# Four hand-over points of a five-part attention kernel rearranged: LayerNorm statistics, weight rounding, row normalisation and first weight splits

**Profiler page.** How to read it: one execution, slowest core, us unless ns; L and a number is a source line. 1 busy time by engine, 2 the same in 40 slices (tenths; PEclk the granted TensorE clock), 3 DMA queues, 4 the chain that set the end, 5 groups by cost and what they waited for, 6 DMA issues and landing times. The chain is left out here.

```text
span 2005.1 us, 36071 instructions
## 1 busy us (share of the span) xinstructions
PE 1895.3 (95%) x13584; PEld 1530.8 (76%) x13584; DVE 1116.0 (56%) x1961; ACT 1155.8 (58%) x2489; POOL 806.2 (40%) x654
## 2 busy tenths in 40 slices
PE   7999988997989999999999999999999979999997
PEld 5666656776878888888888888888888868755554
DVE  6999997887543333334334333333333365378786
ACT  5888875554226665656565656656565553255452
POOL 1000013554125544545444444444454331255664
PEclk9999999999999999999999999999999999899998
DMA  3010002002023212122232222221210110100000
GB/s 98 26 48 25 25 12 98 24 1 86 1 95 114 83 55 95 54 75 74 75 106 74 74 94 76 74 74 53 95 61 35 43 44 1 35 27 22 17 11 22
DMA packets 34810, 110.36 MB, mean 55 GB/s; under 512 B 3536, under 2 KB 12752, under 8 KB 30032
## 3 DMA queue, kind: packets, MB, share of 16 engines
q1 hardware_dynamic: 34640, 108.05, 15.7%
HBM read 101.75 MB, written 6.29 MB: 54 GB/s over the span
## 5 line engine op out<-in xcount | busy, mean ns | idle before, releaser
L1841 ACT ACTIVATE l_probs<-l_psS,l_peak 128x129 f32<-128x129 f32 x512 | 181.4, 367 | 180.2 <-DVE l_peak L1904 179.6
L1056 POOL TENSOR_TENSOR l_s_sb<-l_s_sb,l_peak 128x1024 f32<-128x1024 f32 x96 | 182.8, 1904 | 156.0 <-DVE l_peak L1158 155.7
L1789 POOL TENSOR_TENSOR l_probs<-l_probs,l_rden 128x512 f32<-128x512 f32 x128 | 133.7, 1044 | 223.0 <-DVE l_rden L1907 222.6
L1934 DVE TENSOR_TENSOR l_v<-l_psW,l_vb 128x512 f32<-128x512 f32 x128 | 88.3, 690 | 174.7 <-PE l_psW L41 174.6
L1774 POOL TENSOR_TENSOR l_w_odd<-stage,l_w_odd 128x1024 fp32r<-128x1024 f32 x48 | 114.3, 2381 | 149.3 <-ACT l_w_odd L1817 149.3
L1900 DVE SCALAR_TENSOR_TENSOR l_attT<-l_psA,l_cols,l_attT 128x512 fp32r<-128x512 f32 x128 | 96.0, 750 | 134.0 <-ACT l_attT L1827 134.0
L1860 ACT ACTIVATE l_probsT<-l_psT 128x512 f32<-128x512 f32 x128 | 79.0, 617 | 155.3 <-PE l_psT L2026 155.3
L392 DVE TENSOR_REDUCE l_peak<-l_psS 128x4 f32<-128x1024 f32 x128 | 156.2, 1220 | 15.4 <-PE l_psS L501 14.3
L2057 PEld LDWEIGHTS l_psA<-l_probsT,l_v 128*128 128x128 f32 x1024 | 126.4, 191 | 38.5 <-ACT l_probsT L1860 35.7
L1150 DVE SCALAR_TENSOR_TENSOR l_s_sb<-l_psS,l_mask 128x1024 f32<-128x1024 f32 x96 | 117.2, 1221 | 69.2 <-PE l_psS L1232 68.5
L2057 PE MATMUL l_psA<-l_probsT,l_v 128*128 128x128 f32 x1024 | 143.8, 283 | 9.9 <-ACT l_probsT L1860 9.4
(11 more groups left out here) (190 smaller groups left out, 4725.3 us busy)
## 6 DMA issues: line engine op xcount, KB each, us to landing
stage<-in_l_qkv SPq DMA_DIRECT2D x32, 1536.0 KB, 6.2
l_cT<-ctxT SPq DMA_DIRECT2D x16, 1024.0 KB, 6.4
l_raw_o<-in_l_o SPq DMA_DIRECT2D x32, 512.0 KB, 3.6
ctxT<-l_cT SPq DMA_DIRECT2D x16, 256.0 KB, 2.0
stage<-in_m_w SPq DMA_DIRECT2D x4, 1024.0 KB, 8.7
l_c_raw<-in_ctx SPq DMA_DIRECT2D x16, 128.0 KB, 2.4
l_vb<-in_l_vrows SPq DMA_DIRECT2D x8, 256.0 KB, 5.1
X<-in_x SPq DMA_DIRECT2D x1, 1792.0 KB, 9.6
```

The source lines that it names most:

```text
L1056: pool.tensor_tensor(s_sb[:, s % RING], s_sb[:, s % RING], peak[:, s % RING].rearrange("p (n a) -> p n a", a=1) .to_broadcast([P, UNIT, P] ...
L1789: pool.tensor_tensor(p, p, rden[:, s % 2].rearrange("p (b a) -> p b a", a=1) .to_broadcast([P, GROUP, P]), ALU.mult).then_inc(normed, 1)
L1841: ins = act.activation(probs[:, s % 2, b], psS[:, b, 0:KEYS], ACT.Exp, bias=peak[:, s % 2, b:b + 1], accum_out=den[:, s % 2, b:b + 1])
```

**Starting point.**

| what | value |
|---|---|
| time, median of 3 runs | 2011.07 us (1999.03 to 2011.36) |
| profiled execution, its own time / its span | 2006.87 us / 2005.1 us |
| TensorE matmuls busy | 1895.3 us (95% of the span) |
| TensorE weight loads busy | 1530.8 us (76%) |
| ScalarE busy | 1155.8 us (58%) |
| VectorE busy | 1116.0 us (56%) |
| GpSimd busy | 806.2 us (40%) |
| granted TensorE clock, mean | 0.984 |
| stretch 262 to 292 us (layer 0, late): TensorE / VectorE busy | 26.47 / 27.25 us |
| stretch 470 to 585 us (first feed-forward part): TensorE busy | 102.09 us of 115 |
| stretch 585 to 605 us (wide part, start): TensorE busy, clock | 15.71 us of 20, 0.74 |
| stretch 605 to 1668 us (wide part): TensorE busy | 1043.85 us of 1063 |

**Task.**

```python
h = layer_norm(x, ln_scale, ln_offset)          # ahead of each attention and feed-forward part
x = x + attention(h, ctx) @ wo + bo
h = layer_norm(x, ln_mlp_scale, ln_mlp_offset)
x = x + gelu(h @ w_fc1 + b_fc1) @ w_fc2 + b_fc2
```

**Change tried.** Layer 0's last steps gather the statistics of the next layer's four rows one per step (119 to 122), aggregate at 123 and normalise one row per step (126 to 129); the turning, rounding and first q projection stand 3 to 4 steps later. The rounding of the next layer's weights goes from ScalarE to GpSimd. Layer 3's first value projection goes from step 0 to step 1. In the feed-forward parts the next group's normalisation comes after activation 0 in place of 1, its remainder after activation 4 in place of 6, and GpSimd's bias addition waits for that remainder. In the wide part the first two weight splits go from steps -3 and -2 to -1 and 0, where step 0 then holds three, and the second layer's value bias is made later within its step.

```diff
--- before.py
+++ after.py
@@ -162,8 +162,8 @@
     opening = {-4: ("c", 0), -3: ("p0", 0), -2: ("p1", 0), -1: ("v", 0), 1: ("p2", 0), 3: ("p3", 0), 7: ("v", 1),
                9: ("c", 1)}
 
-    following_uses = {124: "k0", 126: "t0", 128: "t1", 131: "q0"}
-    NEXT_SPLIT, NEXT_STATS, NEXT_NORM, NEXT_ROUND = 112, 122, 124, 130
+    following_uses = {124: "k0", 130: "t0", 131: "t1", 134: "q0"}
+    NEXT_STATS, NEXT_NORM, NEXT_ROUND = 119, 126, 133
 
     def use_at(t):
 
@@ -324,8 +324,6 @@
                 use(s - 1)
                 if (s + 1) % PAIRS == 0 and 1 <= (s + 1) // PAIRS + 1 < BATCH:
                     split((s + 1) // PAIRS + 1)
-                if s == NEXT_SPLIT:
-                    following.act(act, "split")
                 if s == NEXT_ROUND:
                     following.act(act, "round")
                 u = s - LAG
@@ -414,10 +412,12 @@
                                       rden[:, n % NT].rearrange("p q (i a) -> p q i a", a=1)
                                       .to_broadcast([P, LB, 4, DH]), ALU.mult).then_inc(normed, 1)
                 use(s - 1)
-                if s == NEXT_STATS:
-                    following.dve(dve, "statistics")
-                if s == NEXT_NORM:
-                    following.dve(dve, "normalise")
+                if 0 <= s - NEXT_STATS < GROUP:
+                    following.dve(dve, "gather", s - NEXT_STATS)
+                if s == NEXT_STATS + GROUP:
+                    following.dve(dve, "aggregate")
+                if 0 <= s - NEXT_NORM < GROUP:
+                    following.dve(dve, "normalise", s - NEXT_NORM)
                 if s == NEXT_ROUND:
                     following.dve(dve, "round")
 
@@ -578,9 +578,15 @@
     def pool_setup(self, pool):
         pool.memset(self.power[:, :], -0.5).then_inc(self.s_power_set, 1)
 
+    def dve_gather(self, dve, b, x):
+        dve.bn_stats(self.stats[:, b], x(b)).then_inc(self.s_gathered, 1)
+
     def dve_statistics(self, dve, g, x):
         for b in range(GROUP):
-            dve.bn_stats(self.stats[:, b], x(b)).then_inc(self.s_gathered, 1)
+            self.dve_gather(dve, b, x)
+        self.dve_aggregate(dve, g)
+
+    def dve_aggregate(self, dve, g):
         for b in range(GROUP):
             dve.wait_ge(self.s_gathered, g * GROUP + b + 1)
             dve.sem_inc(self.s_gate, 1)
@@ -601,10 +607,13 @@
             for b in range(GROUP):
                 dve.tensor_copy(out[:, b], x(b)).then_inc(self.s_normed, 1)
             return
+        for b in range(GROUP):
+            self.dve_normalise_row(dve, g, b, x)
+
+    def dve_normalise_row(self, dve, g, b, x):
         dve.wait_ge(self.s_rooted, g + 1)
-        for b in range(GROUP):
-            dve.tensor_scalar(out[:, b], x(b), self.mean_var[:, b, 0:1], self.rstd[:, b:b + 1],
-                              ALU.subtract, ALU.mult).then_inc(self.s_normed, 1)
+        dve.tensor_scalar(self.xn[:, b], x(b), self.mean_var[:, b, 0:1], self.rstd[:, b:b + 1],
+                          ALU.subtract, ALU.mult).then_inc(self.s_normed, 1)
 
     def pe_turn_tile(self, pe, g, k, ps, ident):
         for b in range(GROUP):
@@ -710,7 +719,7 @@
             return G, r // GROUP, r // 2 % 2 * 2, r % 2
         return G, r // (2 * GROUP), r // 2 % GROUP, r % 2
 
-    opening = {"v0": 2, "v1": 3} if first else {}
+    opening = {"v0": 2, "v1": 3} if first else {"v0": 1}
 
     def use_group(t, name):
 
@@ -942,10 +951,12 @@
             if what == "split":
                 for k in range(KT):
                     split(dve, k)
-            elif what == "statistics":
-                ln.dve_statistics(dve, 0, lambda b: x_row(0, b))
+            elif what == "gather":
+                ln.dve_gather(dve, ps, lambda b: x_row(0, b))
+            elif what == "aggregate":
+                ln.dve_aggregate(dve, 0)
             elif what == "normalise":
-                ln.dve_normalise(dve, 0, lambda b: x_row(0, b))
+                ln.dve_normalise_row(dve, 0, ps, lambda b: x_row(0, b))
             elif what == "round":
                 ln.dve_lo(dve, 0)
                 open_mask(dve, 0)
@@ -955,6 +966,8 @@
         def pool_opens(pool, what):
             if what == "split":
                 for k in range(KT):
+                    pool.wait_ge(w_in[k], 16)
+                    pool.tensor_copy(w[:, 0, k], w_raw[:, k]).then_inc(w_hi, 1)
                     split(pool, k)
             else:
                 ln.pool_setup(pool)
@@ -1384,10 +1397,12 @@
                 if g > 0:
                     if g + 1 < NG:
                         ln.pool_rstd(pool, g + 1)
-                        pool.wait_ge(ln.s_normed, (g + 2) * GROUP)
+                        pool.wait_ge(ln.s_lo, (g + 2) * KT)
                     elif wide_next:
                         following.pool(pool, "root")
                     pool.wait_ge(added, 2 * g)
+                else:
+                    pool.wait_ge(ln.s_lo, 2 * KT)
                 for b in range(GROUP):
                     pool.tensor_tensor(xb[:, b], X[:, g * GROUP + b:g * GROUP + b + 1, :].rearrange("p a d -> p (a d)"),
                                        rows[:, :], ALU.add).then_inc(x_biased, 1)
@@ -1459,10 +1474,10 @@
                     dve.wait_ge(y_hi, at + 1)
                     dve.tensor_tensor(y[:, g % 2, 1, n], act_out[:, n % 2], y[:, g % 2, 0, n].bitcast(F32),
                                       ALU.subtract).then_inc(y_lo, 1)
-                    if n == 1 and g + 1 < NG:
+                    if n == 0 and g + 1 < NG:
                         dve.wait_ge(ln.s_turned, (g + 1) * KT)
                         ln.dve_normalise(dve, g + 1, lambda b: x(g + 1, b))
-                    if n == HALF + 2 and g + 1 < NG:
+                    if n == HALF and g + 1 < NG:
                         lo(g + 1)
                     if wide_next and g == NG - 1 and n == 1:
                         following.dve(dve, "statistics")
@@ -1564,13 +1579,13 @@
         r = s // H + 1
         return r if s % H == n and 0 < r < ROUNDS else None
 
-    def split_at(s):
+    def splits_at(s):
 
         if s < 1:
-            return {-3: (1, 2), -2: (0, 3), -1: (1, 0), 0: (1, 1)}.get(s)
+            return {-1: [(1, 2)], 0: [(0, 3), (1, 0), (1, 1)]}.get(s, [])
         back, part, lead = {1: (1, 2, 2), 2: (2, 3, 1), 3: (3, 0, 2), 0: (4, 1, 2)}[s % QH]
         j = (s - back) // QH + lead
-        return (j, part) if j < QUADS else None
+        return [(j, part)] if j < QUADS else []
 
     uses = []
     for s in STEPS:
@@ -1788,8 +1803,7 @@
                     p = probs[:, s % 2, :, 0:P]
                     pool.tensor_tensor(p, p, rden[:, s % 2].rearrange("p (b a) -> p b a", a=1)
                                        .to_broadcast([P, GROUP, P]), ALU.mult).then_inc(normed, 1)
-                if split_at(s):
-                    j, part = split_at(s)
+                for j, part in splits_at(s):
                     pool.wait_ge(w_hi, split_count(j, part))
                     split(j, part)
                 if s - 1 in NEXT_SPLIT:
@@ -1891,9 +1904,6 @@
             for s in STEPS:
                 if 0 <= s + LEAD < NQD:
                     value_bias(0, s + LEAD, v[:, 1, s + LEAD])
-                Q, i = divmod(s - ((NG - 1) * H + 6), QH)
-                if i == 0 and 0 <= Q < NQD:
-                    value_bias(1, Q, ev_row[:, :])
                 c = s - 2
                 if 0 <= c < HEADS:
                     dve.wait_ge(a_hi, c + 1)
@@ -1935,6 +1945,9 @@
                 r = rounding(s)
                 if r:
                     ln.dve_lo(dve, r)
+                Q, i = divmod(s - ((NG - 1) * H + 6), QH)
+                if i == 0 and 0 <= Q < NQD:
+                    value_bias(1, Q, ev_row[:, :])
                 if s == NEXT_STATS:
                     dve.wait_ge(added, (NG + 1) * 2 * NQD)
                     following.dve(dve, "statistics")
```

**Predicted.** TensorE, busy 95% of the span, was taken as the bound, so only its gaps at hand-overs could be won. The terms 7 + 1 + 2 - 1 + 1 + 1 = 11 us gave 2000 us, range 1989 to 2011.

**After the run.** New time over old: 0.9959, so close to no change.

The changed kernel takes 1999.78 us (median of 20 runs, 1994.25 to 2005.1) and the kernel before 2007.92 us (median of 20 runs, 1997.78 to 2011.36). The ratio is 0.9959, with a 95% interval of 0.9947 to 0.9972: 8.1 us faster. The two profiled spans differ by less, 2002.0 us against 2005.1 us. Single executions of one kernel differ by more than 10 us, so the stages are compared by their waits and lengths in the profiles and the parts of the change by timed runs.

The account below looks back on a forecast made before the run.

Parts of the forecast that it names:

- Feed-forward: Two feed-forward parts: remainder of group 1's rows ready before TensorE asks, 7 us gained, perhaps 1 us more from earlier normalisation.
- The 1 us from the earlier normalisation: Feed-forward parts: normalising the next group's rows sooner perhaps gains 1 us on top of the remainder's 7 us.
- The opening of the cross-attention layer: End of layer 0: statistics and normalisations spread or moved behind the last maximum give about 2 us; GpSimd's rounding takes about 1.
- GpSimd's rounding: End of layer 0: 4 to 5 us of extra rounding on GpSimd beside a full VectorE takes back about 1 us.
- The wide part's first splits: Wide part's start: the 4.0 us wait for GpSimd's column goes, but a DMA wait and three splits together leave 1 us.
- Layer 3's later value projection: Layer 3: the later projection fills the wait for the masked scores, at most 1.9 us at a time, gaining 1 us.
- The other side: Splits delay GpSimd's second-head normalisation, or the earlier remainder holds back activations: the 11 us go and 5 more, 2016 us.

**Why the prediction was right on the time and wrong in some of its steps.**

The forecast was 2000 us, 11 us of gain; measured were 1999.78 us and a gain of 8.1 us. That the time came within 1 us is luck twice over. The forecast started from 2011.07 us, the median of the first 3 runs of the kernel before, and over 20 runs that kernel has 2007.92 us. And among the steps a gain that was not counted and a loss that was counted as a gain of 1 us cancelled in large part.

The main cause of the gain was named: the edit of the feed-forward parts, which takes away TensorE's two waits of 3.9 us for a remainder and alone gives 9.8 us (ratio 0.9951, 0.9929 to 0.9972). The later value bias gives 5.2 us, and together the two give 12.1 us. The new opening of the cross-attention layer costs 4.6 us.

- **Feed-forward, counted as 7 + 1 us: the mechanism right, the second term not.** TensorE waited 3.9 us in each part for the remainder of group 1. Made two activations sooner and ahead of GpSimd's bias rows it takes 1.29 us in place of 2.34 us, and both waits are gone. The 1 us from the earlier normalisation was not seen: TensorE's waits for normalised rows rose from 3.7 to 5.3 us, because it now comes to group 2's rows sooner than its statistics and roots are ready. With this edit alone the two parts are 4.3 us shorter each in the profiles.
- **The value bias of the second wide layer, not priced: a term put at nothing that was worth 5 us.** The four operations at the head of VectorE's step took 2.54 us each, started behind a split that GpSimd was in, and 0.68 us each at the end of the step, started just ahead of one. With that move alone 5.4 us of TensorE's waits between 1020 and 1140 us went and the kernel took 2003.67 us (ratio 0.9974, 0.9954 to 0.9994). The wait stood in the profile before, as TensorE waiting 9.4 us for the turned probabilities, and was not followed. With the operations at a third place, after most of the split but still ahead of the maximum, 2.9 us of the 5.6 us of waits were left, so in the profile overlap and place each cost about half; the timed ratio of that kernel, 1.0002 (0.998 to 1.0024), doesn't confirm a gain.
- **The opening of the cross-attention layer, counted as 2 - 1 = +1 us: wrong sign.** Alone it costs 4.6 us (ratio 1.0023, 1.0009 to 1.0037). The waits for layer 0's maxima shrink by 1.7 us (5.0 to 3.3), and a new wait of 2.2 us stands before the first q projection. Neither makes the loss: from 262 to 470 us TensorE's waits shrink in all, from 20.0 to 15.9 us, while it is busy for 3.5 us more and gets through 1852 matmuls in place of 1886, at a mean granted clock of 0.93 in place of 0.98. In the three profiles with the new opening the first feed-forward part starts at 477.0 to 480.2 us, in the five without it at 472.4 to 474.1 us. The clock alone doesn't explain that either: the whole change has 0.97 from 262 to 470 us and starts the part at 477.0 us, two kernels with the old opening have 0.96 and start it at 473.4 us and 474.1 us. The cause stays open. GpSimd's rounding, priced at 4 to 5 us of its time, took 1.04 us for each of the two weight tiles, 2.1 us.
- **The wide part's first splits, counted as +1 us: the reasons for counting little were right.** The wait of 4.0 us for GpSimd's column went, and the DMA for the value bias and the three splits in a row gave it back, both as said: the third head's scores start at 612.47 us against 611.93 us before. With everything changed but the value bias the wide part takes 1043.1 us against 1043.5 us before, and with the whole change 1037.8 us against 1037.3 us with the feed-forward edit and the value bias only. Only the profiles show this; the edit was not run alone.
- **Layer 3's later value projection, counted as 1 us: not seen.** TensorE's waits for the masked scores are 11.0 us in 10 times in both profiles. This edit was not run alone either.
- **The other side, 2016 us,** named the splits and held-back activations. The loss that did come was at another hand-over; the kernel with the new opening alone took 2014.22 us.

**What to carry to other kernels.**

Before pricing a moved operation, look up its duration at its old place against the same form elsewhere. Here 2.54 us stood where 0.68 us was due: another engine held it, and what stood behind it in that step paid. Follow every wait of the bounding engine in the stretch that a line of the diff touches, even where the diff calls the line a detail. Don't price an edit by the one wait that it shortens: here 1.7 us of shorter waits came with 4.6 us of loss, and even the sum of TensorE's waits pointed the wrong way. The start and the length of the next stage, over several kernels with and without the edit, showed it.

**What the runs showed of the hardware that was not expected.**

GpSimd is held up by VectorE as well. Its copy of four columns into k_t takes 0.65 us right behind the split, while VectorE's value bias is still running, and 0.19 us in the same step of the changed kernel. And a split that starts 0.16 us after the moved value bias takes 2.77 us in place of 2.38. So the move puts part of the delay on GpSimd, for which TensorE doesn't wait there.

The granted clock after a hand-over differs widely between executions of nearly the same work. In the 18 us from 314 us the profiles of the five kernels with the old opening show 0.72 to 0.91, and those of the three with the new one 0.53 to 0.87. It goes with much of the spread of one kernel's times: of 35 runs of the kernel before, the fastest took 1998.63 us at a mean granted clock of 0.989 and the slowest 2018.67 us at 0.975. Between the kernels it goes with the time only in part. The mean is 0.986 in the runs with the feed-forward edit alone, 0.984 with the feed-forward edit and the value bias, which is the fastest kernel, 0.983 in those of the kernel before and of the whole change alike, and 0.980 in those of the opening alone. So the gain of the whole change isn't a gain of clock, while how much of the single edits' gains and losses is the clock's was not separated from the waits.
